# Layer norm's input load: from GpSimd's queue, one iteration at a time, to SyncE's queue, two iterations ahead

### What does this kernel compute?

```python
xn = _layernorm(x, axis=-1)                 # x: 16 x 2048 x 1024, f16
s = attention(xn, qw, kw, vw, ow)           # 16 heads, rope on Q and K, causal softmax
g = _silu(mixture(xn, Wg, We, be))          # 8 experts of 1024 x 1024, top 2, softmax weights
x = x + s * g
```

### What was edited?

The load of x leaves `ln_s1` for a function of its own, `ln_s0`, issued by SyncE instead of GpSimd. Two tiles are loaded ahead of the loop, and iteration `it` loads tile `it+2`, before anything else of that iteration. Its wait is as before, for ScalarE's read of the tile that held the buffer (`xcd`, set by `ln_s2`).

```diff
+        def ln_s0(t):
+            q = t % 4
+            dma("sync", xst[q][:, :], x_h[t * 128:(t + 1) * 128, :], SX[q],
+                waits=[("eA", tok.get(("xcd", q), 0))])
+
         def ln_s1(t):
             q = t % 4
-            dma("gpsimd", xst[q][:, :], x_h[t * 128:(t + 1) * 128, :], SX[q],
-                waits=[("eA", tok.get(("xcd", q), 0))])
             W("vector", lambda e, q=q: e.reduce_sum(m32[q][:, :],
...
+        ln_s0(0)
+        ln_s0(1)
         for it in range(NT + 8):
+            if it + 2 < NT:
+                ln_s0(it + 2)
             if it < NT:
                 ln_s1(it)
```

### Where does the old version spend its time?

The page is one execution under the profiler, slowest core; times in us unless marked ns, Lnnn a source line. Parts: engine busy times, 40 slices in busy tenths (PEclk is TensorE's granted clock), DMA queues, the critical chain, the costliest instruction groups (busy, mean ns, idle before and its releaser), DMA issues.

```text
span 3097.4 us, 30293 instructions; the slowest of 8 cores (3077.2 to 3097.4 us)
## 1 busy us (share of the span) xinstructions
PE 2232.8 (72%) x9976; PEld 831.9 (27%) x9976; DVE 878.0 (28%) x1529; ACT 964.9 (31%) x1373; POOL 465.8 (15%) x575
## 2 busy tenths in 40 slices
PE   2566566587399779959978990677778807677787
PEld 1222222235144334424433440112121201121211
DVE  2122222244344324414433440222121203121212
ACT  2222222231200100020010001555758604657584
POOL 0233433345000000000000000211111102211111
PEclk9777777787599889969988995588888856788888
DMA  3135454112543165174325607022010090230100
GB/s 113 48 87 103 97 107 108 59 59 69 85 79 55 35 102 92 18 122 69 55 48 96 102 1 199 20 68 64 5 55 1 1 188 4 68 68 1 55 1 28
DMA packets 380486, 203.95 MB, mean 66 GB/s; under 512 B 342944, under 2 KB 351136, under 8 KB 379824
## 3 DMA queue, kind: packets, MB, share of 16 engines
q1 hardware_dynamic: 365552, 134.37, 22.1%
q0 software_dynamic: 14784, 67.66, 9.1%
HBM read 84.28 MB, written 67.37 MB: 49 GB/s over the span
## 4 chain that ended last, share of the span: by engine, by line
PE 58%; ACT 12%; SPq 7%; issue 7%; DVE 5%; POOL 5%; DMA 5%; DVEq 0%; POOLq 0%; ACTq 0%
PE PA L665 15%; PE PB L665 14%; ACT AR L849 8%; SPq L237 7%; PE PV L768 6%; PE PA L416 5%; POOL AR L860 4%; PE PA L894 4%; PE PC L416 4%; PE PB L416 4%; DMA AR<-x_c 3%; PE PA L839 2%; PE PB L839 2%; ACT AR L778 2%; DVE m L293 1%
## 5 line engine op out<-in xcount | busy, mean ns | idle before, releaser
L665 PE MATMUL PA<-AR 128*128 128x512 f16 x2048 | 473.7, 385 | 23.5 <-DMA AR<-we 23.5
L768 PE MATMUL PV<-AR 128*128 128x512 f16 (+6 forms) x1280 | 418.9, 418 | 66.6 <-POOL AR L860 66.4
L665 PE MATMUL PB<-AR 128*128 128x512 f16 x2048 | 464.1, 380 | 0.0
L849 ACT ACTIVATE AR<-PA 128x1024 f16<-128x1024 f32 x320 | 303.1, 947 | 255.1 <-PE PA L839 252.1
L839 PE MATMUL PA<-AR 64*128 64x512 f16 x640 | 148.9, 457 | 298.9 <-DMA AR<-q_sp 144.7
L675 DVE SCALAR_TENSOR_TENSOR AR<-PA,wm,AR 128x512 f32<-128x512 f32 x256 | 192.1, 751 | 419.3 <-PE PA L665 227.6
L849 ACT ACTIVATE AR<-PB 128x1024 f16<-128x1024 f32 (+1 forms) x320 | 276.2, 863 | 90.9 <-PE PB L839 90.2
L860 POOL TENSOR_TENSOR AR<-AR,tri 128x256 f16<-128x256 f16 x256 | 170.7, 667 | 823.7 <-ACT AR L849 800.7
L665 PEld LDWEIGHTS PA<-AR 128*128 128x128 f16 x2048 | 202.9, 99 | 274.2 <-issue 42.2
L665 PEld LDWEIGHTS PB<-AR 128*128 128x128 f16 x2048 | 200.6, 98 | 242.5 <-issue 3.5
L675 DVE SCALAR_TENSOR_TENSOR AR<-PB,wm,AR 128x512 f32<-128x512 f32 x256 | 192.1, 750 | 251.5 <-PE PB L665 233.4
(11 more groups left out here) (99 smaller groups left out, 1721.1 us busy)
## 6 DMA issues: line engine op xcount, KB each, us to landing
we<-we POOLq DMA_DIRECT2D x8, 2048.0 KB, 19.6
out_c<-AR SPq DMA_DIRECT2D x8, 2048.0 KB, 9.7
v_sp<-AR POOLq DMA_DIRECT2D x32, 264.0 KB, 2.4
AR<-v_sp POOLq DMA_DIRECT2D x2, 4224.0 KB, 26.9
AR<-x_c POOLq DMA_DIRECT2D x32, 256.0 KB, 3.5
k_sp<-AR POOLq DMA_DIRECT2D x32, 256.0 KB, 2.9
q_sp<-AR SPq DMA_DIRECT2D x32, 256.0 KB, 2.1
g_sp<-AR SPq DMA_DIRECT2D x32, 256.0 KB, 2.0
```

The costliest lines, as they stand in the source:

```text
L665: sl=slots[ib], half=half: e.matmul(PG[:, 512 * ib:512 * ib + 512], lhs, sl[:, c * D + half * 512: c * D + (half + 1) * 512], start=(c == ...
L768: nkc=nkc, p2=p2, mw=mw: e.matmul(PV2[0:mw, 512 * p2 + w0:512 * p2 + 512], v_sb[:, kc * VF + h * VW:kc * VF + h * VW + mw], expb3[sbk][:, ...
L849: W("scalar", lambda e, PS=PS, sbk=sbk, ev=ev: e.activation(ev(expb3[sbk]), ev(PS), AF.Exp, scale=1.0 / 32.0), waits=[("eT", C["eT"]), ("e ...
```

### How fast was the old version?

| what | value |
|---|---|
| times of two runs | 3098.56 and 3300.61 us |
| the profiled execution, its time | 3098.97 us |
| its span on the slowest core (core 5) | 3097.4 us |
| PE busy; DVE; ACT; POOL | 72%; 28%; 31%; 15% of the span |
| mean granted TensorE clock, 289 to 313 us | 0.72 of full speed |
| mean granted TensorE clock, 600 to 740 us | 0.91 |
| DVE idle before the sum of x (L293), first 700 us | 400.6 us, of it 399.9 until the load of x lands |
| POOL idle before issuing V's stores, first 700 us | 376.1 us, of it 355.7 until ACT evicts V (L431) |
| load of a tile of x, issue to landing | 3.5 us, x32 |
| cast of an expert's weights, issue to landing | 19.6 us, x8 |
| mean busy share of the DMA engines, 289 to 313 us | 0.83 (a cast is in it) |
| mean busy share of the DMA engines, 66 to 289 us | 0.30 |

### What did the forecast say?

The prediction took the first stage to be bound by a loop through five engines, not any engine's work: 3098.97 us less 233 leaves about 2866, plus some 8 for casts gives 2874 us, between 2845 and 2930.

### Faster or slower?

The kernel now needs 7.7% less time.

The kernel with the change takes 2867.58 us (median), the kernel before 3100.54 us; the ratio is 0.9235, with a 95% interval of 0.9217 to 0.9254. That is 233 us less, where 2874 us was forecast.

The account below looks back on a forecast made before the run.

Parts of the forecast that it names:

- GpSimd's place: First stage: GpSimd issues the load of x only behind the store of V, in a loop of 23.90 us a turn.
- The turn of 13.68 us: First stage: with the load out of the loop, one tile takes 13.68 us, as seen at the stage's end.
- The saving of 233 us: First stage: 31 steps at 13.68 us take 424.1 us instead of 657.1, so 233 us go.
- The 8 us for the casts: First stage: casts every 27 us instead of every 47 hold up the stores of K and V, adding some 8 us.
- the 2866 us without this term: Whole kernel: what would be left of the profiled 3098.97 us after the 233 us, before some 8 us for casts.
- The strongest way to the other side: First stage: casts stretch most loads and stores, turn near 22 us, time near 3080 us; within 2% got 0.05.

### Why was the prediction right?

**The main cause.** GpSimd issued the load of x only after it had waited for ScalarE to evict the V of the tile that TensorE had just projected. VectorE summed the loaded tile before it copied the transposes of the next tile to project, so TensorE had to wait for the load in its turn: one loop through five engines, 23.90 us a turn. Issued two iterations ahead, the load leaves the loop, and a turn takes 13.68 us. The proof is the run that did only this, with the load still on GpSimd: 2866.29 us, ratio 0.9251 (0.9221 to 0.9281), against 2867.58 us and 0.9235 for the whole change. The other part alone, SyncE's queue with nothing ahead, took 2984.92 and 2989.99 us, about half of the gain.

**That GpSimd's place was the trouble: half right.** The prediction put the wait down to the load standing behind the store of V on GpSimd, and gave the way out both to SyncE's queue and to the two iterations. That was the wait in the trace, but another queue is no cure by itself: on SyncE the load stood behind the store of Q, which waits for the rope, and one load landed 10.10 us after it was issued, in the loop again. With the load two iterations ahead it makes no difference which of the two engines issues it: 2866.29 us on GpSimd's queue, 2867.58 on SyncE's. The Trainium skill says in "DMA: Bandwidth & Descriptors", section "Issuing engines are not separate DMA queues", that DMAs of all issuing engines run on the same 16 DMA engines and that spreading them saves only the time of issuing; these two times agree. With nothing ahead SyncE's queue saved some 113 us, or 4.5 for each of 25 turns, far more than the 0.54 us that an issue takes on GpSimd: a load also waits for what stands ahead of it in its queue, and there that was another wait.

**The turn of 13.68 us: right.** It was read from the end of the stage before the change, where no load was left, and the middle of the stage now runs at it: 13.68 us from one eviction of Q to the same one of the next tile, with the chain's time three quarters in the projections. The last step of the stage, which has no transposes, takes 10.63 us, so the transposes with their copies and the eviction cost the other 3.05.

**The saving of 233 us: right.** The forecast put 31 steps of 13.68 us, 424.1 us, in place of 657.1. The eight cores took 421.6 to 431.4 us, mean 425.1, against a mean of 660.6 before: 235.5 us less. The last of the 31 steps is really the one of 10.63 us, so the stage could go down to 421.1 us; the longer steps of some cores about make up for that. The stages behind gave nothing back: as a mean of the eight cores 2355.0 us passed before and 2360.2 after, from the last such eviction to the end of the span.

**What a turn had lost.** Of the 9.4 us that a turn got shorter (23.1, the mean of the 25 steps with a load on the profiled core, less 13.68), about 2.5 were a consequence in the clock: TensorE had stood still for 8.61 us, and the first matmuls behind it took 0.43 us each, at the lower level of 1.2 GHz, and then 0.22. Rows of TensorE in the kernel before, the first from its timeline, the others from the chain of waits:

```profile
295.86 0.42 PE L356 MATMUL PV<-idn,AR 128*128 128x128 f16 x2 [8.61 <-DVE AR L367]
...
297.80 0.85 PE PA L416 x2
...
303.71 0.45 PE PA L416 x2
```

In the kernel before, with matmuls added to fill that gap, the steps at a granted clock of 1.00 and without a cast were about 20.6 us long, 2.5 us less than 23.1. Over all turns that run gave less, 1.6 us on the four cores whose clock stayed off 0.81 and 29 us of the whole time, so 2.5 is the most that it shows. The other 6.9 us of the 9.4 are what is left, the waiting. The clock is thus not the main cause, though the trace of before, with its mean granted clock of 0.72, invites the thought.

**The 8 us for the casts: not seen in the total, and the way was wrong.** The prediction added 8 us because the casts would hold up the stores of K and V in their queue. On the slowest core no wait for a store of K or V ended a step. What was held up there was a table of sines on SyncE's queue, 29.22 us to landing instead of a median of 4.1, and with it VectorE's rope: one step of 23.71 us, 10 us too long. Two other cores had a step of 18 us, in each of which a load of x took over 29 us and came some 4 us late. The time hardly shows it: in that execution the core with the step of 23.71 us had a span only 2.0 us longer than the next slowest, none of whose steps was over 16 us (2862.5 and 2860.5 us), and the measured 2867.58 us lies nearer to the 2866 us without this term than to 2874. With the casts in every third iteration no step on any core was over 15.60 us, and the time was 2868.28 us. That makes the casts' nearness the likely reason for the long steps; it was one run, and which of the shared parts held the table back was not tried.

**The strongest way to the other side** was a turn that stays near 22 us because the casts stretch most loads. They do stretch them, with medians from 3.5 to 5.5 us for x and 19.6 to 22.4 us for a cast and single loads of x up to 29.8 us, but two iterations are 27 us, and over all eight cores only two of 256 sums of x waited for their load, 4.4 and 4.0 us.

### What carries over to other kernels?

When a load at the head of a pipeline shows as the wait of an engine in every turn, follow what its issue waited for: if that is the previous tile's end, the load is part of a loop, and the whole of it (wait, landing, the work that needs it, and the clock that fell meanwhile) comes back once it is issued early enough; here two turns were, and one was not tried. Changing the queue alone trades one wait to stand behind for another, and here brought half. The stretch where the pipeline drains and no loads are left already shows how fast the loop can turn; the gain is the difference times the number of turns, as long as the other engines' work fits into the shorter turn.

### What did the runs show of the hardware that was not expected?

**VectorE got slower when its work came to lie beside GpSimd's.** In the turn of the kernel before that is shown here, GpSimd's rope of K was over at 298.27 us, before VectorE scaled and roped from 298.55 us on. Now both run at once. The timeline of VectorE in the kernel before, 298 to 302 us:

```profile
299.29 0.42 DVE L465 TENSOR_TENSOR AR<-AR 128x512 f16<-128x512 f16 x1
299.62 0.42 DVE L467 TENSOR_TENSOR AR<-AR 128x512 f16<-128x512 f16 x1
```

and after, the same operations, 286 to 302 us:

```profile
296.36 2.26 DVE L346 TENSOR_SCALAR AR<-AR,rc 128x1024 f16<-128x1024 f16 x1
...
298.88 1.37 DVE L468 TENSOR_TENSOR AR<-AR 128x512 f16<-128x512 f16 x1
300.17 1.38 DVE L470 TENSOR_TENSOR AR<-AR 128x512 f16<-128x512 f16 x1
```

An earlier turn shows where it ends, VectorE's rope beside the last of GpSimd's operations and behind it:

```profile
113.88 1.16 POOL L503 TENSOR_TENSOR AR<-AR 128x512 f16<-128x512 f16 x1
113.94 1.38 DVE L472 TENSOR_TENSOR AR<-AR 128x512 f16<-128x512 f16 x1
115.42 0.43 DVE L475 TENSOR_TENSOR AR<-AR 128x512 f16<-128x512 f16 x1
```

0.42 us became 1.37, and the scaling of a tile, 0.49 us in the turn of the kernel before, became 2.26. The DMA engines are not the reason: the 0.42 us of the kernel before were measured beside a cast, issued at 290.41 us and 20.0 us on its way. The sum of x did not change, 1.22 us beside GpSimd and without it. In sum VectorE's busy time rose from 878.0 to 995.9 us, with the same 1529 instructions. It cost nothing here: VectorE is busy for 296.76 of the 431 us from 72 to 503 us, and the chain of a turn runs through TensorE. A kernel with a full VectorE could not hide it. The Trainium skill states, in "SBUF — State Buffer", section "Who interferes with whom", that VectorE and GpSimd share one pair of ports, that an operation of VectorE with two inputs in SBUF contends with one of GpSimd that reads SBUF, and that in some modes one with a single input does too, the engine that comes first holding the pair for its whole instruction. The trace agrees that they contend: the rope's operations are 0.95 us longer, the scaling 1.77 us, beside operations of GpSimd of 1.15 to 1.44 us. Which instruction blocked which, and for how long, the rows do not settle; the first operation of the rope (L463) kept its 0.41 us at 298.54 us beside one of GpSimd.

**The granted clock stood at 0.81 on some cores.** In the kernel before with added matmuls three matmuls took 0.79 us on core 0 while the granted clock was 0.81, against 0.67 at 1.00. It came by pairs of cores: from 300 to 320 us cores 0 and 1 were at 0.81, cores 2 and 3 at 1.00, and TensorE was busy for 19.56 and 18.53 us of the 20 on cores 0 and 2:

```profile
300.00:320.00 20.00, 19.56 (x79) 8.11 (x76) 2.54 (x7) 3.66 (x9) 7.50 (x8) 0.81 0.66 120
300.00:320.00 20.00, 18.53 (x87) 8.02 (x84) 4.10 (x10) 5.90 (x12) 7.36 (x8) 1.00 0.78 139
```

A TensorE without a gap is not enough for it: in the second stage of the kernel with the change, from 900 to 1000 us, TensorE was busy for 100.00 of 100.00 us on all eight cores at a granted clock of 1.00. The Trainium skill's "TensorE: Matmul & The Clock Gate", section "Seeing it yourself", tells of a limiter on the current that takes a whole die, four of the cores, to 13/16 of the clock; the 0.81 is near that, but here cores 0 and 1 had it while cores 2 and 3 of the same die did not. No run here shows what set it.
